# Where the half turns of an attention output and its normalisation stand within a unit of the pipeline

## What was changed

The half turns stand in the second and the sixth step of a unit (`out_step`: 1 + 4 * h), the normalisation in the seventh. Three outputs, those of the last pass after its first unit (q >= KT), keep the places of before; there the ring takes the bank that was used longest ago.

```diff
@@ -202,12 +202,26 @@
         TAIL_RING = (0, 1, 4, 5, 7)
         LAST_OUT = {(3 * KT, "out", 0): 4, (3 * KT + 1, "out", 1): 2}
 
+        def out_step(q, last, h):
+
+            return h if last and q >= KT else 1 + 4 * h
+
+        def turned_out(i, q, h):
+
+            at = out_step(q, type(i) is int and i > 0, h)
+            return start_of(i, q - at, 0) if q >= 0 and q % KT == at else None
+
+        def normalised_out(i, q):
+
+            at = 2 if type(i) is int and i > 0 and q >= KT else 6
+            return start_of(i, q - at, 0) if q >= 0 and q % KT == at else None
+
         def ring_order(q, last):
 
             exps = [(q, "exp", p) for p in range(QH) if not last or q + LEAD_COL < STEPS]
             maxima = [(q, "max", pair) for pair, lead in ((0, LEAD_MA), (1, LEAD_MB))
                       if (q + lead) % KT == 0 and (not last or q + lead < STEPS)]
-            return exps[:2] + maxima + exps[2:] + [(q, "out", h) for h in range(2) if q % KT == h]
+            return exps[:2] + maxima + exps[2:] + [(q, "out", h) for h in range(2) if q % KT == out_step(q, last, h)]
 
         def ring_tables():
 
@@ -222,10 +236,11 @@
                 age = {at: n for n, at in enumerate(holder)}
                 for q in range(STEPS):
                     for item in ring_order(q, last):
-                        at = bank[item]
-                        if last and q >= TAIL:
-                            at = LAST_OUT.get(item, min(TAIL_RING, key=lambda n: age.get(n, -1)))
+                        if last and q >= KT:
+                            at = LAST_OUT.get(item, min(TAIL_RING if q >= TAIL else RING, key=lambda n: age.get(n, -1)))
                             bank_last[item] = at
+                        else:
+                            at = bank[item]
                         past[last][item] = holder.get(at)
                         holder[at] = item
                         age[at] = q * 16 + len(age) + ring_order(q, last).index(item)
@@ -586,8 +601,8 @@
                     if p == 1 and start_of(i, q, LEAD_ACC):
                         copy_acc(stream(i, q, LEAD_ACC)[0] + 1)
                 for h in range(2):
-                    if start_of(i, q - h, 0):
-                        copy_out(i, q, stream(i, q - h, 0)[0] + 1, h)
+                    if turned_out(i, q, h):
+                        copy_out(i, q, turned_out(i, q, h)[0] + 1, h)
                 piece, n = PIECES.get(q, (None, 0))
                 if piece == "turn":
                     modulate(n)
@@ -832,8 +847,8 @@
                 if now:
                     for m in range(2 * now[2], 2 * now[2] + 2):
                         row_max(now[0] + 1, m)
-                if start_of(i, q - 2, 0):
-                    u, t, _ = stream(i, q - 2, 0)
+                if normalised_out(i, q):
+                    u, t, _ = normalised_out(i, q)
                     normalise(u + 1, i // 2, i % 2 * 2 + t // 2, t % 2)
                 piece, n = tail_piece(i, q)
                 if piece == "turn":
@@ -1059,8 +1074,8 @@
                     if p == 1 and start_of(i, q, LEAD_MB):
                         turn_max(i, q, stream(i, q, LEAD_MB)[0] + 1, 1)
                 for h in range(2):
-                    if start_of(i, q - h, 0):
-                        turn_out(i, q, stream(i, q - h, 0)[0] + 1, h)
+                    if turned_out(i, q, h):
+                        turn_out(i, q, turned_out(i, q, h)[0] + 1, h)
                 piece, n = PIECES.get(q, (None, 0))
                 if piece == "turn":
                     turn_xn(n)
```

## The program it belongs to

```python
h = _layernorm(x) * (1 + ca) + sa
q, k, v = h @ w_q.T, h @ w_k.T, h @ w_v.T            # 2 x 1024 tokens, 16 heads of 8 channels
scores = jnp.einsum('bqhd,bkhd->bhqk', q, k) * HEAD_DIM ** (-0.5)
weights = jax.nn.softmax(scores, axis=-1)
out = jnp.einsum('bhqk,bkhd->bqhd', weights, v)
x = x + ga * (out.reshape(B, S, D_MODEL) @ w_o.T)
h = _layernorm(x) * (1 + cb) + sb
x = x + gb * moe(h)                                  # gelu(h @ w1[e]) @ w2[e], weighted, + bias
```

## Baseline

| | before |
|---|---|
| median of 3 runs | 458.89 us (457.25 to 459.85) |
| the profiled execution's own time | 459.19 us |
| its span in the trace | 457.3 us |
| TensorE matmul busy | 420.0 us, 92% |
| VectorE busy | 361.8 us, 79% |
| ScalarE busy | 328.3 us, 72% |
| maxima, line 776 | 256 of 1218 ns, 301.1 us busy |
| exponentials, line 580 | 512 of 604 ns, 270.4 us busy |
| half turns, line 990 | 64 of 299 ns, 13.7 us busy |
| mean granted TensorE clock | 0.959 |

### Its profile

One profiled execution on the slowest core, in us unless ns is written; L12 is line 12 of the kernel. 1 busy time (PEld: TensorE's weight loads), 2 busy tenths in 40 slices (PEclk: granted clock), 3 DMA queues, 4 the chain that ended last, 5 costly groups with the idle time before them and its releaser, 6 DMA issues.

```text
span 457.3 us, 8387 instructions
## 1 busy us (share of the span) xinstructions
PE 420.0 (92%) x2470; PEld 127.2 (28%) x2470; DVE 361.8 (79%) x465; ACT 328.3 (72%) x674; POOL 30.3 (7%) x95
## 2 busy tenths in 40 slices
PE   7776889999999999999999999999999999999996
PEld 6421311222222222122222222222222223344442
DVE  5777798889898989989898989999899945344433
ACT  1623347888888889889887988888898889833332
POOL 2014200320000000000000000000000000000000
PEclk9956659999999999999999999999999999999999
DMA  5294080002000100100020011002000060032220
GB/s 152 71 271 100 0 278 0 0 4 55 16 18 20 49 18 2 52 13 18 0 52 18 13 32 33 18 0 52 13 18 2 25 254 23 25 92 69 69 70 23
DMA packets 25578, 23.28 MB, mean 51 GB/s; under 512 B 3778, under 2 KB 22724, under 8 KB 25428
## 3 DMA queue, kind: packets, MB, share of 16 engines
q1 hardware_dynamic: 25120, 22.81, 17.2%
q10 hardware_dynamic: 436, 0.20, 0.2%
HBM read 14.30 MB, written 7.36 MB: 47 GB/s over the span
## 4 chain that ended last, share of the span: by engine, by line
PE 59%; DVE 16%; issue 13%; ACT 7%; DMA 2%; POOL 1%; DVEq 1%; ACTq 0%; SPq 0%; POOLq 0%
PE ps L1003 19%; DVE negmax L776 14%; PE ps L951 13%; PE ps L971 8%; PE ps L1031 6%; PE ps L1038 6%; ACT probs L580 6%; PE ps L911 2%; DMA w_nat<-in_L_attn_w_v_dram 1%; PE ps L1023 1%; DMA k_buf<-k_rows 1%; DVE o_rec L782 1%; PE ps L916 1%; POOL resid L457 0%; PE ps L1015 0%
## 5 line engine op out<-in xcount | busy, mean ns | idle before, releaser
L776 DVE TENSOR_REDUCE negmax<-ps 128x1 f32<-128x1024 f32 x256 | 301.1, 1218 | 31.7 <-PE ps L951 29.7
L580 ACT ACTIVATE probs<-ps 128x512 f32<-128x512 f32 x512 | 270.4, 604 | 49.1 <-PE ps L971 46.7
L951 PE MATMUL ps<-k_buf,q_buf 48*128 48x512 bf16 x512 | 154.6, 401 | 18.5 <-DVE negmax L776 14.4
L971 PE MATMUL ps<-q_buf,k_buf 50*128 50x512 bf16 x512 | 164.0, 388 | 5.0 <-ACT probs L580 1.3
L1003 PE MATMUL ps<-probs,v_st 128*9 128x512 f32 x1024 | 134.7, 598 | 0.0
L951 PEld LDWEIGHTS ps<-k_buf,q_buf 48*128 48x128 bf16 x512 | 35.4, 95 | 158.9 <-DVE negmax L776 112.4
L971 PEld LDWEIGHTS ps<-q_buf,k_buf 50*128 50x128 bf16 x512 | 38.9, 93 | 58.1 <-ACT probs L580 49.7
L803 DVE TENSOR_TENSOR probs<-probs,gate_b 128x512 f32<-128x512 f32 x32 | 22.1, 692 | 34.2 <-ACT probs L558 34.2
L558 ACT ACTIVATE probs<-ps 128x512 f32<-128x512 f32 x32 | 19.1, 596 | 33.8 <-PE ps L1031 33.7
L1031 PE MATMUL ps<-h_t,w_sb 128*128 128x512 f32 x64 | 32.7, 596 | 0.2 <-ACT probs L580 0.2
L1038 PE MATMUL ps<-probs,w_sb 128*128 128x512 f32 x64 | 32.4, 592 | 0.0
(11 more groups left out here) (97 smaller groups left out, 156.8 us busy)
## 6 DMA issues: line engine op xcount, KB each, us to landing
w_sb<-in_L_ffn_w_dram SPq DMA_DIRECT2D x16, 256.0 KB, 2.8
q_buf<-q_rows SPq DMA_DIRECT2D x32, 96.0 KB, 2.1
k_buf<-k_rows SPq DMA_DIRECT2D x16, 192.0 KB, 3.3
gate_b<-gate_rows SPq DMA_DIRECT2D x1, 2048.0 KB, 7.1
q_rows<-split SPq DMA_DIRECT2D x3, 384.0 KB, 3.4
v_st<-v_all SPq DMA_DIRECT2D x8, 144.0 KB, 2.2
x_sb<-in_L_attn_x_dram SPq DMA_DIRECT2D x4, 256.0 KB, 4.8
q_buf<-mrow_sb SPq DMA_DIRECT2D x64, 2.0 KB
```

Of the source, the lines that this page charges most:

```text
L580: ac.activation(probs[:, kt % PRING, col_head(i, q, p), :], ps[:, ring_bank(i, q, "exp", p), :], ACT.Exp, scale=SCALE).then_inc(s["exp_don ...
L776: v.tensor_reduce(negmax[:, pair, par, t:t + 1], row_scores[m % 2].rearrange("p a k -> p (a k)"), AX.X, ALU.max, negate=True).then_inc(s[" ...
L951: mm = pe.matmul(row_scores[m % 2][:, a, :], q_buf[buf][rows, pair, t * P:(t + 1) * P], k_buf[buf // 2][rows, pair, a * 512:(a + 1) * 512] ...
L971: pe.matmul(ps[:, ring_bank(i, q, "exp", p), :], k_buf[buf // 2][rows, pair, kt * P:(kt + 1) * P], q_buf[buf][rows, pair, :], start=True, ...
```

## Measured

Change in run time: -0.56%.

The changed kernel takes 455.48 us (median of 4 runs, 455.06 to 456.41); the kernel before 459.24 (457.25 to 459.85, 4 runs). The ratio is 0.9944 with a 95% interval of 0.9918 to 0.9970: faster by 0.3 to 0.8%, 1.4 to 3.8 us. The prediction was 456.3 us.

The account below looks back on a forecast made before the run. The prediction took three almost equally loaded engines, tied together, to bound the 16 attention units. About 0.2 us saved in each of 13 units, 2.6 us, led from 458.9 to 456.3 us, range 452.5 to 459.8.

Parts of the forecast that it names:

- the ring: Three PSUM banks in the attention units; a half turn takes a place, so a score tile waits for one exponential more.
- the half turns would still cost what they did, apart or together: In the attention units' steps: each half turn still costs about 0.48 us, in neighbouring steps or apart.
- the copy's delay would hide under VectorE's: In the normalisation's step: the accumulator copy's 0.2 us on the ring hide under the 0.5 us that VectorE is behind.
- 0.2 us a unit: Saving claimed per attention unit from the hidden copy; 13 of the 16 outputs move, 13 x 0.2 = 2.6 us.
- The way to the slower side: In attention units: half turn, copy and normalisation add up, 0.2 us a unit more, 461.5 us; chance of slower 0.13.

## Looking back

### Why the prediction was right, and where its size was off

The main cause: the normalisation on VectorE now falls into the step with ScalarE's copy of the accumulator, so that two delays that used to be paid one after the other, in different steps of a unit, run at the same time. With the normalisation alone moved and the half turns left where they were, four units of attention took 82.62 us against 82.61 for the full change and 83.16 before. With the copy cut from 512 to 64 columns, the kernel before gained 0.75 us in four units (82.41), the changed one nothing (82.61).

Point by point:

- That the half turns would still cost what they did, apart or together, held: a step with one takes 2.87 us against 2.38 for a plain step, before and after. With the turns back in neighbouring steps the time was 455.52 us, beside 455.48 for the full change.
- That the copy's delay would hide under VectorE's held as a mechanism. The copy's own step stayed at 2.57 us; it is the normalisation that became cheaper, 2.80 + 2.38 us for its step and the one behind it instead of 2.90 + 2.44, because VectorE, which had idled 0.25 us after each copy, now works in that time. With the normalisation one step further back the idle 0.25 us returned, and the time was 458.44 us, not to be told from the 457.92 of the kernel before. The value tiles of the kernel before from which its 2.90 and 2.44 are read:

```profile
226.48 1.05 PE L1003 MATMUL ps<-probs,v_st 128*9 128x512 f32 x8
...
229.38 1.05 PE L1003 MATMUL ps<-probs,v_st 128*9 128x512 f32 x8
...
231.82 1.05 PE L1003 MATMUL ps<-probs,v_st 128*9 128x512 f32 x8
```

- The size was off: 0.2 us a unit was predicted, 0.14 came; from the first copy to the fourteenth, 13 units, the trace shows 1.76 us, and to the end of the span 1.7, not 2.6. Three of four units gained 0.16 to 0.18 us, close to the 0.19 that the copy had cost; the fourth gained 0.04 (20.93 us before, 20.89 after between two copies). In that one the two instructions of the normalisation, a reciprocal and a product, lie further apart than in the others. The product of that unit in the loop's first and second pass, in the kernel before and then in the changed one (in brackets idle time and what ended it):

```profile
102.68 0.29 DVE L784 TENSOR_TENSOR heads<-o_raw,o_rec 128x128 f32 x1 [0.39 <-DVE o_rec L782]
...
185.84 0.29 DVE L784 TENSOR_TENSOR heads<-o_raw,o_rec 128x128 f32 x1 [0.38 <-DVE o_rec L782]
```

```profile
111.61 0.29 DVE L799 TENSOR_TENSOR heads<-o_raw,o_rec 128x128 f32 x1 [0.76 <-DVE o_rec L797]
...
194.23 0.29 DVE L799 TENSOR_TENSOR heads<-o_raw,o_rec 128x128 f32 x1 [0.51 <-DVE o_rec L797]
```

In the second pass the product waits 0.38 us before and 0.51 after; the 0.13 us between them are what this unit gained less than the others. In the first pass the gap grew by 0.37 us, in the third by 0.12. In the other three units of each pass it is 0.14 to 0.27 us in both kernels. The gap reaches the unit's length in full: units of the changed kernel with gaps of 0.14, 0.26 and 0.51 us take 20.53, 20.65 and 20.89. So 13 x 0.17 us less the 0.62 by which the three long gaps grew leaves 1.6 us, against the 1.7 measured. In the long gap of the second pass two register operations of the product's line stand on VectorE's queue, 0.19 and 0.07 us, but they are the same in both kernels; why the gap grew stays open.
- The total came out at 455.48 us where 456.3 were predicted, closer than its terms. The first copy of the accumulator, ahead of everything that was moved, started between 86.86 and 89.13 us in the six profiled executions of this study, 2.3 us apart, more than the effect itself. The median difference of 3.8 us can hold such differences too; the interval of the ratio (1.4 to 3.8 us) holds the 1.7 us that the trace shows. So the mechanism is worth about two thirds of the forecast, and that the total agrees so well is partly luck, by what happened ahead of it.
- The way to the slower side, that turn, copy and normalisation would add up when close together, did not happen. In the changed kernel the copy's step and the next take 2.57 + 2.80 us with the long copy and 2.38 + 2.99 with the short one, 5.37 both times: what makes the ring late and what makes VectorE late delay the same tiles here, and of the two only the larger is paid.

The Trainium skill, page "Perfetto Trace Analysis", section "Identifying the Most-Contended Engine", calls the engine with the highest occupancy the most contended one, to be optimised first, and judges TensorE's headroom by other measures. Next to TensorE's matmuls that is VectorE here, 79% busy. Its busy time stayed, 361.8 us before and 362.5 after, and what went away was one of its waits in each unit: here the waits at the steps told more than the shares.

### What to carry to other kernels

In a pipeline in which two engines pace each other, list each engine's extra work by the step in which it delays the next tile; it is worth trying extras of different engines in the same step, where here they overlapped. The check is cheap: shorten one of the two suspected delays; if the time doesn't move, and the next step grows by what this one lost, the two overlap. Here the copy's step lost 0.19 us and the next one gained 0.19. For effects of half a per cent, measure between two repeated instructions of the trace, such as the copies here, since the part ahead of them can differ by more than the effect.

### What the runs showed that was not expected

The normalisation one step too late made four units longer than before the change, 83.72 us against 83.16: in one unit of the four it then stands at the end of the loop's body, and VectorE idles 0.26 us behind it without waiting for another engine. A place in a loop can thus have a price of its own. And the gap between the two instructions of the normalisation, 0.14 to 0.27 us in most units, is long once in each pass of the loop, 0.38 or 0.39 us before the change and 0.50 to 0.76 after it; in a chain as tight as this, the growth reached the end.
